# A pipelined attention and feed-forward phase: the turned input in another PSUM bank, and three vector steps in another order

**Trace summary.** The page is one execution under the profiler, slowest core; times in us unless marked ns, Lnnn a source line. Parts: engine busy times, 40 slices in busy tenths (PEclk is TensorE's granted clock), DMA queues, the critical chain, the costliest instruction groups (busy, mean ns, idle before and its releaser), DMA issues. The chain is left out here.

```text
span 2729.1 us, 50977 instructions
## 1 busy us (share of the span) xinstructions
PE 2537.1 (93%) x18663; PEld 1609.1 (59%) x18724; DVE 2168.4 (79%) x3976; ACT 1815.1 (67%) x2814; POOL 1052.9 (39%) x1243
## 2 busy tenths in 40 slices
PE   7889999999999999999999998649999999999974
PEld 4545566566566566566566565447667666666741
DVE  6779788888888888888888887346888788878876
ACT  6777577577577577577577576345777676767753
POOL 1122233333333222233333233104666666666754
PEclk9999999999999999999999999769999999999987
DMA  6543332332332332332332231530000000000000
GB/s 177 178 135 117 119 121 79 118 123 80 116 121 89 112 122 94 110 121 97 109 121 97 94 120 51 192 122 13 17 21 24 21 21 20 13 28 21 17 12 16
DMA packets 86679, 230.65 MB, mean 85 GB/s; under 512 B 9120, under 2 KB 34848, under 8 KB 77344
## 3 DMA queue, kind: packets, MB, share of 16 engines
q1 hardware_dynamic: 86432, 227.37, 24.6%
HBM read 197.46 MB, written 29.88 MB: 83 GB/s over the span
## 5 line engine op out<-in xcount | busy, mean ns | idle before, releaser
L794 DVE SCALAR_TENSOR_TENSOR m_xbc<-m_raw,m_cw,m_xbc 128x512 f32<-128x512 f32 x960 | 808.3, 842 | 158.7 <-ACT m_xbc L601 137.5
L163 PE MATMUL m_pj<-m_xs,m_wp 128*128 128x512 f16 x1536 | 586.0, 382 | 2.5 <-DVE m_wp L777 2.4
L164 PE MATMUL m_pj<-m_xs,m_wp 128*128 128x512 f16 x1536 | 585.6, 381 | 0.0
L165 PE MATMUL m_pj<-m_xs,m_wp 128*128 128x512 f16 x1536 | 584.8, 381 | 0.0
L310 POOL COPY m_tails<-m_raw 128x3 f32<-128x3 f32 x320 | 82.7, 258 | 761.4 <-ACT m_xbc L601 761.4
L600 ACT ACTIVATE m_raw<-m_pj 128x512 f32<-128x512 f32 x320 | 189.4, 592 | 204.5 <-PE m_pj L165 204.0
L606 ACT ACTIVATE m_xbc<-m_xbc 128x512 f32<-128x512 f32 x320 | 201.4, 629 | 106.9 <-DVE m_xbc L794 105.8
L165 PEld LDWEIGHTS m_pj<-m_xs,m_wp 128*128 128x128 f16 x1536 | 151.0, 98 | 183.5 <-issue 4.0
L163 PEld LDWEIGHTS m_pj<-m_xs,m_wp 128*128 128x128 f16 x1536 | 153.9, 100 | 164.3 <-issue 13.4
L601 ACT ACTIVATE m_xbc<-m_pj,m_cb,m_cw 128x512 f32<-128x512 f32 x320 | 246.8, 771 | 0.0
L164 PEld LDWEIGHTS m_pj<-m_xs,m_wp 128*128 128x128 f16 x1536 | 150.9, 98 | 153.6 <-issue 2.7
(11 more groups left out here) (249 smaller groups left out, 5969.4 us busy)
## 6 DMA issues: line engine op xcount, KB each, us to landing
m_wp<-parts SPq DMA_DIRECT2D x56, 1536.0 KB, 6.9
m_cumB<-cums SPq DMA_DIRECT2D x64, 512.0 KB, 3.7
m_ecB<-ecums SPq DMA_DIRECT2D x128, 128.0 KB, 2.9
parts<-m_wp SPq DMA_DIRECT2D x8, 1536.0 KB, 6.2
m_xin<-in_x SPq DMA_DIRECT2D x8, 1024.0 KB, 10.0
m_xr<-in_x SPq DMA_DIRECT2D x8, 1024.0 KB, 6.9
x<-m_xr SPq DMA_DIRECT2D x32, 256.0 KB, 2.0
a_big<-x SPq DMA_DIRECT2D x32, 256.0 KB, 2.7
```

The source lines that it names most:

```text
L163: eng.matmul(out, ahi(k), bhi(k), start=(k == 0), stop=False)
L164: eng.matmul(out, ahi(k), blo(k), start=False, stop=False)
L165: mm = eng.matmul(out, alo(k), bhi(k), start=False, stop=(k == n - 1))
L794: dve.scalar_tensor_tensor(out=acc, in0=raw[t % 2][:, k:k + T], scalar=cw[:, ch:ch + 1, k], in1=acc, op0=ALU.mult, op1=ALU.add).then_inc(S ...
```

**Starting point.**

| what | before |
|---|---|
| time, median of 3 runs | 2728.98 us (2728.97 to 2729.48) |
| the profiled execution: its time, its span | 2730.89 us, 2729.1 us |
| PE, DVE, ACT, POOL busy over the span | 93%, 79%, 67%, 39% |
| PE, DVE, ACT, POOL busy from 2200 to 2300 us | 97.91, 83.16, 72.19, 64.17 us of 100 |
| granted PE clock from 2200 to 2300 us, and over the last 129 us | 1.00, 0.81 |

**Task.**

```python
x = _layernorm(x + mixer(x))                     # first phase: mixer; its sum is stored as x1
# second phase
q = x @ Wq                                       # 16 heads of 64
attn = softmax(q_h @ k_h.T * 64 ** -0.5)         # 77 context rows
x = _layernorm(x + (attn @ v) @ Wo + bo)
h = act_quant(layernorm(x) * g1 + b1)            # round(h * 127 / max|h|) per row
h = gelu(h @ ternary(w1).T + b1)                 # 512 -> 2048 ("f1")
h = act_quant(layernorm(h) * g2 + b2)
x = _layernorm(x + h @ ternary(w2).T + b2)       # 2048 -> 512 ("f2")
```

**Modification.** The turned input goes to bank 7, which holds the output projection at the end of a turn. PE's turning now waits for the residual sum that read bank 7, and the wait for the softmax subtractions stands ahead of the q projection, which writes banks 0 and 1. On DVE the two steps that quantise the f1 row are put ahead of the residual sum, and the variance of the first norm ahead of the output row.

```diff
 # PE
-                    if live(1, age, cc):
-                        pe.wait_ge(S["p_sub"], m * 3)
+                    if not isinstance(m, int) or m >= 3:
+                        pe.wait_ge(S["cst"], (m - 3) * CH["cst"] + 1)
                     for k in range(KD):
-                        tr = pe.transpose(bank[2][:, k * P:(k + 1) * P], xa[:, cc % 2, k * P:(k + 1) * P], ident[:, :])
+                        tr = pe.transpose(bank[7][:, k * P:(k + 1) * P], xa[:, cc % 2, k * P:(k + 1) * P], ident[:, :])
                     tr.then_inc(S["xT"], 1)
...
                 if live(0, age, cc):
                     pe.wait_ge(S["xlo"], m + 1)
+                    if live(1, age, cc):
+                        pe.wait_ge(S["p_sub"], m * 3)
 # ACT
-                    act.activation(xhi[:, :, :].rearrange("p k t -> p (k t)"), bank[2][:, :], ACT.Copy).then_inc(S["xhi"], 1)
+                    act.activation(xhi[:, :, :].rearrange("p k t -> p (k t)"), bank[7][:, :], ACT.Copy).then_inc(S["xhi"], 1)
 # DVE
-                    dve.tensor_tensor(xlo[:, :, :].rearrange("p k t -> p (k t)"), bank[2][:, :],
+                    dve.tensor_tensor(xlo[:, :, :].rearrange("p k t -> p (k t)"), bank[7][:, :],
                                       xhi[:, :, :].rearrange("p k t -> p (k t)"), ALU.subtract).then_inc(S["xlo"], 1)
...
+                if quantised:
+                    behind("dst_", m - 3, 11)
+                    dve.tensor_scalar(hx, hx, qs[:, 0:1], MAGIC, ALU.mult, ALU.add).then_inc(S["dst_"], 1)
+                    if gelued:
+                        dve.wait_ge(S["hq_T"], m - 3)
+                    behind("dst_", m - 3, 12)
+                    dve.tensor_scalar(hq[:, :], hx, -MAGIC, None, ALU.add).then_inc(S["hq_set"], 1)
                 if attended:
                     dve.wait_ge(S["wo_full"], m - 1)
...
                     dve.scalar_tensor_tensor(out=x2[:, cc % 2, :], in0=bank[7][:, :], scalar=1 / WSCALE, in1=x1b[:, (c - 2) % NC, :],
                                              op0=ALU.mult, op1=ALU.add).then_inc(S["cst"], 1)
-                if quantised:
-                    behind("dst_", m - 3, 11)
-                    dve.tensor_scalar(hx, hx, qs[:, 0:1], MAGIC, ALU.mult, ALU.add).then_inc(S["dst_"], 1)
-                if attended:
                     behind("cst", m - 2, 1)
                     dve.bn_stats(st["c"][:, 0, :], x2[:, cc % 2, :]).then_inc(S["cst"], 1)
-                if quantised:
-                    if gelued:
-                        dve.wait_ge(S["hq_T"], m - 3)
-                    behind("dst_", m - 3, 12)
-                    dve.tensor_scalar(hq[:, :], hx, -MAGIC, None, ALU.add).then_inc(S["hq_set"], 1)
-
-                if attended:
                     averaged("c", "cst", m - 2, 2)
+                    behind("cst", m - 2, 3)
+                    dve.tensor_scalar(vr["c"][:, :], mv["c"][:, 1:2], EPS, None, ALU.add).then_inc(S["cst"], 1)
                 if output:
                     dve.wait_ge(S["pw_f"], m - 6 + 1)
                     dve.tensor_scalar(o, o, mv["f"][:, 0:1], rs["f"][:, 0:1], ALU.subtract, ALU.mult).then_inc(S["out_set"], 1)
                 if attended:
-                    behind("cst", m - 2, 3)
-                    dve.tensor_scalar(vr["c"][:, :], mv["c"][:, 1:2], EPS, None, ALU.add).then_inc(S["cst"], 1)
                     row = x2[:, cc % 2, :]
                     dve.wait_ge(S["pw_c"], m - 1)
                     dve.tensor_scalar(row, row, mv["c"][:, 0:1], rs["c"][:, 0:1], ALU.subtract, ALU.mult).then_inc(S["x2_set"], 1)
```

**Estimate beforehand.** It took a closed loop through DVE and PE as the bound: PE waits of 0.64 and 0.41 us, 1.05 together, less some 0.2, leave 0.85 us; times 28 turns, 24 us less, giving 2705 us, range 2694 to 2716 us.

**After the run.** Faster: a run takes 0.82% less time than it did.

The changed kernel takes 2707.98 us (median of 4 runs, 2706.76 to 2708.74) against 2729.23 us before in the same comparison: a ratio of 0.9918, 95% interval 0.9901 to 0.9935. The prediction was 2705 us, with a range of 2694 to 2716 us.

What follows compares the result with a forecast made beforehand.

Steps and rivals of the forecast that it cites:

- The total: Second phase: 0.85 us gained on each of about 28 full turns of 38, 24 us in all.
- PE's wait for the softmax subtractions: PE's weight loads, second phase: waiting 14.7 / 23 = 0.64 us a turn, counted as gain.
- matmuls that still run: PE, when the loads stop: a matmul still runs, so some 0.2 us a turn was taken off the 1.05 us.
- PE's wait for the first f1 eviction: PE, second phase: waiting (13.3 - 3.9) / 23 = 0.41 us a turn without the longest, counted as gain.
- The norm on DVE: DVE, from residual sum to end of the norm: some 0.8 us of 3.81 us should go.
- DVE's allowance: DVE, losing its idle time at the residual sum, allows about as much gain as PE's 0.85 us a turn.
- The strongest way to the other side: DVE becomes the limit, quantising steps delay the sum, dependent steps stand back to back: 0.3 us more a turn, 2737 us; slower 0.03.

**Why the prediction was right, and where its sum was wrong.**

**The main cause.** A turn of the second phase is one closed way through DVE and PE, and the change shortens it in two places that add up. On DVE the way leads from the residual sum over the norm and the softmax maxima to the first f1 evictions, in which DVE reads f1, the first feed-forward product, out of its PSUM banks; the second half of f1 on PE waits for the first of them (the gate); from there PE works through to attention times V, the output projection and the next sum. The starts in one plain turn of each kernel, in us:

| kernel | sum to first f1 evictions | to second half of f1 | to attention times V | to next sum | turn |
|---|---|---|---|---|---|
| before | 5.33 | 0.89 | 2.63 | 17.00 | 25.85 |
| turned input in bank 7 alone | 5.33 | 0.89 | 2.25 | 17.00 | 25.47 |
| new order of the vector steps alone | 4.91 | 0.89 | 2.63 | 16.99 | 25.42 |
| both, the change | 4.91 | 0.89 | 2.25 | 17.00 | 25.05 |
| the change and one more DVE step | 5.24 | 0.89 | 2.26 | 16.99 | 25.38 |
| the change with a shorter output row | 4.68 | 0.97 | 2.26 | 16.99 | 24.90 |

The order takes 0.42 us off the first stretch, the bank 0.38 us off the third, and nothing else moves: 0.42 + 0.38 = 0.80 us a turn. The times follow: ratio 0.9962 with the bank alone, 0.9948 with the order alone, 0.9918 with both. Only with the shorter row, where the output row's last step works on 8 of its 512 columns, does the second half of f1 no longer start 0.89 us behind the evictions (in most of its turns it is 0.93 us, and the turn 24.86 us).

**The total: right in part by luck.** The prediction put 0.85 us on each of 28 turns, 24 us, and the phase gained 23.9 us from its first residual sum to its last. But 23 plain turns of 0.80 us make only 18.5 us of that; 4.7 us come from the three turns at the ends of the loop passes and 0.7 us from turns that fill and drain the pipeline, and none of these was priced by itself.

**PE's wait for the softmax subtractions: right gate, less time.** The prediction took the 0.64 us that PE's weight loads waited for the subtractions a turn. With the bank moved alone this wait vanished and 0.38 us came of it: 0.12 us stayed as the distance behind the last f1 load, and the turning took 0.15 us longer, now that it stands right behind f1 matmuls that still run. The prediction had taken off some 0.2 us for matmuls that still run; it was 0.27 us.

**PE's wait for the first f1 eviction: on the way, but misread.** The prediction counted this wait as 0.41 us a turn, (13.3 - 3.9) / 23. Two waits of 3.9 us lie in that total, not one, both where a loop pass ends; without them it is (13.3 - 2 x 3.9) / 22 = 0.25 us. With the order alone this wait is gone from the plain turns (8.7 us in 4 waits are left, of 13.3 us in 24). The rest of the 0.42 us is a wait that the prediction did not name: PE turned the quantised f1 row 2.27 us after the start of the scores (2417.70 to 2419.97 us), held up by the last quantising step, and turns it 2.10 us after it with the order alone (2432.10 to 2434.20 us), where that step is done earlier. 0.25 + 0.17 = 0.42 us, which is also what the norm on DVE got shorter. That this is so near to the 0.41 us is chance.

**The norm on DVE: half of what was forecast.** The prediction had some 0.8 us going from the 3.81 us between the start of the residual sum and the end of the norm; it was 0.42 us. Two steps of 0.48 and 0.41 us went ahead of the sum, into idle time of 0.88 us that they fill. But behind the sum they had stood in the shadow of dependent steps. Without them the statistics follow the sum by 0.72 us (1.00 us before) and the aggregate follows the statistics by 0.85 us (0.92 us before): 0.35 us gained. Moving the variance ahead of the output row brings it 0.30 us nearer to the aggregate (0.52 to 0.22 us), but POOL's power behind it goes from 0.55 to 0.78 us, and the last step starts 1.05 us after the variance instead of 0.82 us. The sum is 0.28 + 0.07 + 0.30 - 0.23 = 0.42 us. With the variance left behind the row, the turn was only 0.07 us longer, 25.12 us.

**DVE's allowance: right for another reason.** The prediction said that DVE, which loses its idle time at the sum, allows about as much as PE. DVE's way is in fact what still sets the turn. One more DVE step of 0.34 us behind the norm made the turn 0.34 us longer (25.39 us, 2718.11 us), and with the output row cut to 8 of its 512 columns, so that the power was back at 0.55 us, the turn fell to 24.86 us in most turns (2701.67 us). PE meanwhile shows 25.05 us busy in a turn of 25.05 us: its full busy time, up to modelled ends, hides the wait. The Trainium skill, page "Perfetto Trace Analysis", section "Identifying the Most-Contended Engine", says that matmul busy time is not a good measure of how close a kernel is to roofline, because pipelined PE instructions look smaller in the trace. The trace agrees that busy time misleads, though here it looks larger: at full busy time the turn still followed DVE by 0.34 us up and by up to 0.19 us down.

**The strongest way to the other side** was that the two quantising steps would delay the sum and dependent steps would stand back to back, for 2737 us. The second half of it happened, but as part of the shorter norm's 0.42 us and not as a loss. The sum itself starts right as the projection ends (its last matmul runs from 2402.81 for 0.38 us, the sum starts at 2403.23 us), so that they do not delay it.

What stays open: why the turns at the ends of the loop passes gained 1.1 to 2.4 us each. In the traces, one of each kernel, these three turns take 89.4 to 90.4 us together in the three kernels with the variance behind the output row (before, the bank alone, the change with the variance left behind) and 85.2 to 86.9 us in the four with it ahead, so the gain seems to come with that move; DVE stands idle before the softmax maxima where two passes meet, for 3.98 and 4.04 us before and 3.06 and 3.28 us after, and the profile shows nothing that it waits for. Open is also what sets the turn at 24.86 us once DVE's way is shorter still.

**What to carry to other kernels.**

Where a turn of a pipeline is a closed way through two engines, price a change by what it takes off that way, step by step with the dependent steps beside each other, and not by the idle time that the engines show: the idle time of PE in a turn before was 0.54 us (25.85 - 25.31), and the turn got 0.80 us shorter. A step that moves out of a chain gives back only what it added beyond the wait that it covered. To find out whether an engine at full busy time is the limit, lengthen the other one by a known step and see whether the turn follows.

**What the runs showed of the hardware.**

A POOL power on 128x1 took 0.55 us with no full-width DVE step beside it and 0.78 us beside a DVE tensor_scalar step of 128x512 float32 that had started 0.16 us ahead of it; the DVE step grew from 0.52 to 0.54 us. It came back to 0.55 us both with the row put ahead of it and with the row cut to 8 columns. Another power of the same size, for the output row, shows the same where it started first. Before and after:

```profile
2416.78 0.55 POOL L1314 TENSOR_TENSOR a_rsf<-a_vrf,a_half 128x1 f32<-128x1 f32 x1 [4.12 <-DVE a_vrf L1718]
...
2402.09 0.79 POOL L1314 TENSOR_TENSOR a_rsf<-a_vrf,a_half 128x1 f32<-128x1 f32 x1 [4.12 <-DVE a_vrf L1720]
```

In the kernel after, the quantising step, also a tensor_scalar of 128x512, starts at 2402.36 us, 0.27 us behind this power; the power grew by 0.24 us and the step from 0.48 to 0.49 us.

The Trainium skill, page "SBUF — State Buffer", section "Who interferes with whom", says that DVE in certain fast modes, which tensor_scalar can enter, and POOL share a pair of memory ports, and that the one that issues first holds them for its whole instruction while the other waits. The trace agrees that the two cost each other time, but not with the rest: POOL lost 0.23 to 0.24 us in either order of the recorded starts, and DVE 0.01 to 0.02 us. And a power that began its 0.55 us only after the row's end (2405.09 + 0.54) would have ended at 2406.18 us; it ended at 2406.03 us, so part of it ran beside the row. Starts and ends on POOL are rough in the profile, and no run shows which mode the DVE steps ran in.
